# Layer 2's chunk inverses: four sequences on GpSimd inside the products stage, four on VectorE after it

## The edit

Where and when the blocks are inverted, and by which queue the first factors come.

The blocks of sequences 0 to 3 are read back in the products stage, after sequence 3, and inverted by GpSimd behind its last normalisation, two systems to a partition; they are stored before that stage ends. `invert_chunks` then treats sequences 4 to 7 alone, on VectorE, two systems to a partition. In the recurrence the first quarter's factors of sequences 4 to 7 are loaded by ScalarE's queue; all others stay on SyncE's.

```diff
# chunk_products
@@ sync
                         sp.dma_start(store.akv_dram[b, :, :, at:at + 32].rearrange("c s k -> s c k"),
                                      akv[32 * h:32 * h + 32, b % 2, n, :, :]).then_inc(akv_saved[b % 2], 16)
+                if b == HB - 1:
+                    sp.wait_ge(l_saved, HB * 64)
+                    sp.dma_start(early_l[:, :, :, :], first_half(store.l_dram)).then_inc(early_loaded, 16)
+            sp.wait_ge(early_done, 1)
+            sp.dma_start(first_half(t_dram), early_t[:, :, :, :]).then_inc(early_saved, 16)
+            sp.wait_ge(early_saved, 16)
             sp.wait_ge(l_saved, BATCH * 64)
@@ gpsimd
                 normal_x(b)
+            set_unit(pool, early_t)
+            pool.wait_ge(early_loaded, 16)
+            rows_off(pool, early_l, early_t, SYS, lambda size: outer[:, :, 0:size], early_done)
# both blocks call these now
+def set_unit(pool, t_sb):
+    pool.memset(t_sb[:, :, :, :], 0.0)
+    pool.drain()
+    pool.memset(t_sb[:, :, :, :].rearrange("p c s t -> p c (s t)")[:, :, 0:CHUNK * CHUNK:CHUNK + 1], 1.0)
+    pool.drain()
+def rows_off(eng, l_sb, t_sb, n, buf, done):
+    for j in range(CHUNK - 1):
+        shape = [P, n, j + 1, CHUNK - 1 - j]
+        size = shape[2] * shape[3]
+        out = buf(size).rearrange("p s (l i) -> p s l i", i=shape[3])
+        eng.tensor_tensor(out, l_sb[:, :, j:j + 1, j + 1:CHUNK].to_broadcast(shape),
+                          t_sb[:, :, 0:j + 1, j:j + 1].to_broadcast(shape), ALU.mult)
+        eng.drain()
+        rest = t_sb[:, :, 0:j + 1, j + 1:CHUNK]
+        eng.tensor_tensor(rest, rest, out, ALU.subtract)
+        eng.drain()
+    eng.sem_inc(done, 1)
# invert_chunks
-    SYS, MINE = 4, 3
+    SYS, HB = 2, BATCH // 2
-        outer_p = sb("outer_p", [P, 1, CHUNK * CHUNK // 4 + CHUNK])
-        outer = core.ps(name + "_outer", [P, MINE * 512], ctx=ctx)
+        outer = core.ps(name + "_outer", [P, SYS, 512], ctx=ctx)
+        late = lambda a: a[HB:BATCH].rearrange("b h (g c) s t -> (b h g) c s t", c=SYS)
-            rows_off(pool, MINE, 1, lambda n, size: outer_p[:, :, 0:size])
-            rows_off(dve, 0, MINE, lambda n, size: outer[:, :].rearrange("p (s k) -> p s k", s=MINE)[:, :, 0:size])
+            rows_off(dve, l_sb, t_sb, SYS, lambda size: outer[:, :, 0:size], done)
# chunk_recurrence
@@ sync
-            load(sp, range(BATCH))
+            load(sp, 0, range(HB))
+            for i in range(1, CHUNKS // PART):
+                load(sp, i, range(BATCH))
@@ scalar
+            load(act, 0, range(HB, BATCH))
```

More of the change, by code:

```diff
@@ L2634, with chunk_products @@
 CHUNKS = SEQ // CHUNK
-def chunk_products(core, name, A, store, table_rows):
+def chunk_products(core, name, A, store, table_rows, t_dram):
     nc = core.nc
@@ L2646, in chunk_products @@
     akv_saved = [core.sem(f"{name}_akv_saved{i}") for i in range(2)]
-    l_saved = core.sem(name + "_l_saved")
+    l_saved, early_loaded, early_done, early_saved = (core.sem(f"{name}_{n}") for n in (
+        "l_saved", "early_loaded", "early_done", "early_saved"))
+    SYS, HB = 2, BATCH // 2
     fetched = [core.sem(f"{name}_fetched{i}") for i in range(2)]
@@ L2668, in chunk_products @@
         vb = sb("vb", [P, SEQ])
+        early_l, early_t = sb("early_l", [P, SYS, CHUNK, CHUNK]), sb("early_t", [P, SYS, CHUNK, CHUNK])
+        outer = sb("outer", [P, SYS, CHUNK * CHUNK // 4 + CHUNK])
+        first_half = lambda a: a[0:HB].rearrange("b h (g c) s t -> (b h g) c s t", c=SYS)
         ps = core.ps(name + "_ps", [P, 8, 512], ctx=ctx)
@@ L3002, in invert_chunks @@
         l_sb, t_sb = sb("l", [P, SYS, CHUNK, CHUNK]), sb("t", [P, SYS, CHUNK, CHUNK])
-        outer_p = sb("outer_p", [P, 1, CHUNK * CHUNK // 4 + CHUNK])
-        outer = core.ps(name + "_outer", [P, MINE * 512], ctx=ctx)
+        outer = core.ps(name + "_outer", [P, SYS, 512], ctx=ctx)
+        late = lambda a: a[HB:BATCH].rearrange("b h (g c) s t -> (b h g) c s t", c=SYS)
         block = ctx.enter_context(nc.Block())
[L3007 to L3018, removed]
         @block.sync
         def _(sp):
-            sp.dma_start(l_sb[:, :, :, :], store.l_dram.rearrange("b h (g c) s t -> (b h g) c s t", c=SYS)).then_inc(loaded, 16)
+            sp.dma_start(l_sb[:, :, :, :], late(store.l_dram)).then_inc(loaded, 16)
             for b in range(BATCH):
@@ L3026, in _ @@
                   .then_inc(operands_loaded, 16)
-            sp.wait_ge(done, 2)
-            sp.dma_start(t_dram.rearrange("b h (g c) s t -> (b h g) c s t", c=SYS), t_sb[:, :, :, :]).then_inc(saved, 16)
+            sp.wait_ge(done, 1)
+            sp.dma_start(late(t_dram), t_sb[:, :, :, :]).then_inc(saved, 16)
             sp.wait_ge(operands_loaded, 16 * BATCH)
@@ L3033, in _ @@
         def _(pool):
[L3034 to L3037, removed]
+            set_unit(pool, t_sb)
             pool.sem_inc(started, 1)
-            pool.wait_ge(loaded, 16)
-            rows_off(pool, MINE, 1, lambda n, size: outer_p[:, :, 0:size])
         @block.vector
@@ L3069, in chunk_recurrence, with load @@
         COL_A, COL_U = 0, P
[L3071 to L3076, removed]
+        def load(eng, i, seqs):
+            for b in seqs:
+                for h in range(RHEADS):
+                    eng.dma_start(t_all[row4(b % 4), b // 4, PART * i:PART * i + PART, h, :],
+                                  t_dram[b, h, PART * i:PART * i + PART].rearrange("c s t -> s c t")).then_inc(t_loaded[i], 16)
         @block.sync
         def _(sp):
-            load(sp, range(BATCH))
+            load(sp, 0, range(HB))
+            for i in range(1, CHUNKS // PART):
+                load(sp, i, range(BATCH))
         @block.gpsimd
@@ L3334, in layer2_attention @@
             store.og = og
-            chunk_products(core, "l2p", A, store, TABLE_ROWS)
+            chunk_products(core, "l2p", A, store, TABLE_ROWS, t_dram)
             store.akv = core.sb("l2a_akv", [P, 2, CHUNKS, 3 * P], ctx=ctx)
```

## The program it belongs to

```python
def step(state, inp):
    qt, kt, vt, at, bt, ot = inp
    old = jnp.einsum('bhvk,bhk->bhv', state, kt)
    erase = jnp.einsum('bhv,bhk->bhvk', old, kt)
    write = jnp.einsum('bhv,bhk->bhvk', vt, kt)
    ...
    state = a4 * (state - b4 * erase) + b4 * write
    read = jnp.einsum('bhvk,bhk->bhv', state, qt)
    ...
final_state, outs = jax.lax.scan(step, state0, xs)
```

## Where the time went without the edit

| what | us |
|---|---|
| median of three runs (2878.94 to 2881.02) | 2880.6 |
| the profiled execution: its own time | 2880.43 |
| the profiled execution: its span | 2878.7 |
| the span's start to the load of the blocks to invert | 1517.7 |
| inversion, first multiply to issue of the store | 1527.2 to 1578.0 |
| first solve of the recurrence | 1601.0 |

### Its profile

How to read it: one execution, slowest core, us unless ns; L and a number is a source line. 1 busy time by engine, 2 the same in 40 slices (tenths; PEclk the granted TensorE clock), 3 DMA queues, 4 the chain that set the end, 5 groups by cost and what they waited for, 6 DMA issues and landing times. The chain is left out here.

```text
span 2878.7 us, 44520 instructions
## 1 busy us (share of the span) xinstructions
PE 2000.5 (69%) x15882; PEld 1162.5 (40%) x15901; DVE 1666.1 (58%) x4167; ACT 1090.9 (38%) x1713; POOL 1158.1 (40%) x1637
## 2 busy tenths in 40 slices
PE   3865362357997699957870663488277889489999
PEld 2430031243443467744550441366134444234444
DVE  5999946336654623336876466622266776545555
ACT  2768440005675023324540122022045557244444
POOL 4767610012311236646306430151543420177676
PEclk9985575678998799987775675589578999699999
DMA  3552020303220125542336200132333230052230
GB/s 86 124 137 89 0 89 3 64 10 42 34 38 1 35 81 179 179 115 45 60 50 155 32 4 2 30 105 74 59 52 51 42 46 3 2 132 43 60 62 11
DMA packets 197960, 174.77 MB, mean 61 GB/s; under 512 B 103210, under 2 KB 167500, under 8 KB 195436
## 3 DMA queue, kind: packets, MB, share of 16 engines
q1 hardware_dynamic: 181356, 127.21, 20.3%
q0 software_dynamic: 14656, 43.15, 5.1%
q10 hardware_dynamic: 1728, 1.57, 0.4%
HBM read 111.96 MB, written 39.26 MB: 53 GB/s over the span
## 5 line engine op out<-in xcount | busy, mean ns | idle before, releaser
L1452 ACT ACTIVATE l3a_pT<-l3a_ps_s 128x1024 f32<-128x1024 f32 x160 | 163.3, 1025 | 123.4 <-PE l3a_ps_s L1338 122.9
L983 ACT ACTIVATE l1a_pT<-l1a_ps_s 128x1024 f32<-128x1024 f32 x160 | 161.6, 1024 | 69.1 <-PE l1a_ps_s L898 68.2
L673 POOL TENSOR_TENSOR l3f_act<-l3f_act,l3f_wb 128x512 f32<-128x512 f32 x128 | 172.4, 1347 | 10.2
L1324 PE MATMUL l3a_ps_m<-l3a_kT,l3a_qT 57*128 57x384 bf16 (+3 forms) x512 | 130.4, 324 | 65.5 <-DMA l3a_qT<-l3a_mT 26.3
L631 DVE TENSOR_SCALAR l3f_gate<-l3f_ps_g,l3f_b 128x512 f32<-128x512 f32 x128 | 96.1, 751 | 131.8 <-PE l3f_ps_g L561 131.8
L613 ACT ACTIVATE l3f_up<-l3f_ps_u,l3f_b 128x512 f32<-128x512 f32 x128 | 88.0, 687 | 213.5 <-PE l3f_ps_u L564 213.5
L561 PE MATMUL l3f_ps_g<-xT,l3f_w 128*128 128x512 f32 x256 | 132.1, 598 | 11.0 <-DMA l3f_wb<-l3f_rows_dram 11.0
L3845 DVE SCALAR_TENSOR_TENSOR l1f_act<-l1f_ps_u,l1f_w,l1f_gate 128x256 f32<-128x256 f32 x132 | 63.8, 484 | 119.7 <-ACT l1f_gate L3823 119.7
L574 PE MATMUL l3f_ps_y<-l3f_act,l3f_w 128*128 128x512 f32 x256 | 131.4, 596 | 0.9 <-POOL l3f_act L673 0.8
L564 PE MATMUL l3f_ps_u<-xT,l3f_w 128*128 128x512 f32 x256 | 131.6, 596 | 0.0
L663 POOL TENSOR_SCALAR l3f_up<-l3f_up 128x512 f32<-128x512 f32 x128 | 78.6, 614 | 130.8 <-ACT l3f_up L613 129.2
(11 more groups left out here) (752 smaller groups left out, 5556.1 us busy)
## 6 DMA issues: line engine op xcount, KB each, us to landing
l3f_wb<-l3f_rows_dram SPq DMA_DIRECT2D x7, 2048.0 KB, 14.9
l0s_x_dram<-l0s_part SPq DMA_DIRECT2D x16, 384.0 KB, 2.6
l2a_akv_dram<-l2p_akv SPq DMA_DIRECT2D x96, 64.0 KB, 2.0
l2a_akv<-l2a_akv_dram SPq DMA_DIRECT2D x8, 768.0 KB, 19.9
l2f_w<-L_w SPq DMA_DIRECT2D x8, 768.0 KB, 4.3
l3a_kT<-l3a_part SPq DMA_DIRECT2D x96, 64.0 KB
table_y<-l1f_y SPq DMA_DIRECT2D x44, 128.0 KB, 1.8
l1a_qT<-l1a_q_turned SPq DMA_DIRECT2D x84, 64.0 KB
```

The costliest lines, as they stand in the source:

```text
L673: pool.tensor_tensor(act_out[:, s % RING, :], act_out[:, s % RING, :], wb[:, b % 2, e, :], ALU.mult)\
L983: act.activation(pT[:, g % 2, u, :, :], ps_s[:, n % 2, :, :], ACT.Exp, scale=SCALE)\
L1324: pe.matmul(ps_m[:, par, at:at + w], qT6[rows(par, k), i, p, t * P:(t + 1) * P], kT6[rows(par, k), i, p, 0:w], start=(at, p) == items[0][0 ...
L1452: act.activation(pT[:, g % 2, u, :, :], ps_s[:, n % 2, :, :], ACT.Exp, scale=SCALE)\
```

## Measured

The kernel needs nearly the same time, 0.16% less.

The changed kernel takes 2876.6 us (median of 20 runs, 2870.5 to 2882.3); the kernel before, on the same chips, 2881.1 us (20 runs). The ratio is 0.9984, with a 95% interval of 0.9976 to 0.9992: about 4.5 us less. The profiled execution took 2876.9 us, span 2875.1 us.

A forecast was written before the change was run, and what follows sets the result against it. The prediction saw a chain of stages that do not overlap, all on the path that sets the end. Its terms, +20 - 12 - 4 - 7 = -3 us, gave 2878 us, range 2861 to 2892.

The forecast's parts named there:

- a products stage that ends later: Products stage: GpSimd's inversion and the early store behind it were to end the stage near 1538, 20 us later.
- VectorE's smaller inversion: Late inversion after the products stage: VectorE's share falls from three systems to two, 50.8 to 39 us, 12 saved.
- smaller loads and stores: Around the late inversion: load, clearing and store of half the data were to save perhaps 4 us.
- the first factors: Start of the recurrence: 32 transfers issued one by one take 16.3 us; two queues should need 9 to 10, 7 saved.
- the band within 0.2%: Whole kernel: a time within 0.2% of the kernel before, chance 0.33, beside faster 0.41 and slower 0.26.
- GpSimd was to set the end of the products stage: Products stage: GpSimd, at 60% pace in the first 50 us beside VectorE, ends near 1532, not by 1508.
- GpSimd alone: GpSimd's inversion of two systems with VectorE nearly idle: 55 us, from 1.05 us per 512 elements plus 0.15 between instructions.
- That early finish of GpSimd: Products stage: GpSimd's inversion done by 1515 would give a kernel time of 2861 us, the low end of the range.

## Looking back

### Why the prediction was right in the number and wrong about the engine

The forecast was 2878 us with a gain of some 3 us; measured were 2876.6 us and 4.5 us, a ratio of 0.9984. The sum was +20 us for a products stage that ends later, -12 for VectorE's smaller inversion, -4 for smaller loads and stores, and -7 for the first factors. The gain lies in the band within 0.2%, which had been given a chance of 0.33, less than the 0.41 for a faster kernel.

**The main cause.** The measured gain is that of the two queues. With them alone, on the kernel before, the ratio was 0.9970 (0.9960 to 0.9981), 8.7 us less; the wait for the first factors falls from 16.3 to 8.9 us, because 32 transfers that were issued one by one are issued by two engines at once. With the split of the inversions alone it was 1.0008 (0.9999 to 1.0018): nothing to be had from the larger part of the change. The split takes 13.0 us from VectorE's inversion (50.8 to 37.8 us) and 6.5 us from load, clearing and store, and gives 19.3 us back at the end of the products stage in one trace, 21.8 us in two others. It thus came out even in the first and cost some 2 us in the others. Beside it the queues' 7.4 us leave, in a second trace of the whole change, a first solve 4.8 us earlier than before, close to the 4.5 us measured.

**The step that failed: GpSimd was to set the end of the products stage, with VectorE's products ending where they ended before.** GpSimd's end came out about as forecast, 72.1 us for its 62 instructions where the forecast had about 75, but by two errors that offset each other: alone they take 61.8 us and not 55, and beside VectorE GpSimd kept 86% of that pace (61.8 of 72.1) where the forecast gave it 60%. And VectorE's products themselves end 16.8 us later, and then the 12 saves of the last sequence, and behind them on the same queue the early store: it was issued 4.6 us after GpSimd was done. The forecast counted what VectorE costs GpSimd and not what GpSimd costs VectorE. That the +20 came out near 19.3 is luck: two delays of about the same length run side by side, GpSimd's and VectorE's.

**What holds VectorE up** was shown three ways. With GpSimd's arithmetic left out and all else kept, the kernel took 2858.8 us, 17.6 us less than the whole change. With GpSimd's arithmetic put after the products, its 62 instructions took 61.8 us instead of 72.1, and VectorE's products ended 240.9 us after the stage's first load instead of 253.8 (236.9 before). With GpSimd busy for 60.3 us but only writing, a product of two tiles in SBUF took 683 ns as before the change, against 1355 ns beside GpSimd's reads; copies stayed slow (1029 ns against 416). Products with an operand in PSUM, TensorE's result buffer, kept their 0.68 us throughout. The rule of the Trainium skill, page "SBUF — State Buffer", section "Who interferes with whom", that a GpSimd instruction which only writes doesn't contend with a two-input one, is borne out by these numbers.

**How much of the 16.8 us that is.** In the trace that shows them, all of it as far as its rows tell: in its last three sequences VectorE is busy for 66.4 us instead of 48.1, and it waits no longer for TensorE in the last one than before the change (2.14 us for its 16 matmuls, 2.18 before). Without GpSimd's arithmetic VectorE still ended 4.6 us later than before, but for other reasons: 3.7 us are longer waits for TensorE, which ran at 1.2 GHz all through the last sequence, where the kernel before had a granted clock of 0.99 and then 0.66 (3.78 against 2.09 us for the same 16 matmuls), and 0.8 us came from VectorE's instructions beside GpSimd's clearing of its tile. What changed the grant stays open.

**The other terms.** VectorE's inversion was forecast at 39 us and took 37.8. Load, clearing and store were forecast to save 4 us and saved 6.5: load 9.5 to 5.3 us, store 6.7 to 4.4. The first factors were forecast to save 7 us and saved 7.4. GpSimd alone was estimated at 55 us and takes 61.8: the single instruction of 512 elements (1.05 us) stood for all, but the subtracts are slower, 1.15 to 1.27 us at about that size. That early finish of GpSimd, which was to give 2861 us, was thus out of reach even without VectorE.

### What to carry to other kernels

Work moved to an idle GpSimd was not free for VectorE: price it in both directions, by the VectorE instructions beside it that read two SBUF tiles or copy within SBUF. Each of those may wait for a GpSimd instruction to end; here VectorE was busy for 18.3 us more beside 61.8 us of GpSimd's work. When an estimate says that an engine sets a stage's end, ask what else leaves the stage by the same queue. And where a stage begins by waiting for many small transfers issued one after the other, a second idle queue may be worth more than a rearrangement of the arithmetic: here it gave 8.7 us alone, more than the whole change did.

### What the runs showed of the hardware that was not expected

- The two engines hold each other up in turn: beside GpSimd's reads a 0.68 us product of VectorE lasts up to 1.66 us, and GpSimd's 1.10 us multiply 1.36 us. A copy of 16 elements a partition, 0.18 us alone, took 0.85 us on average.
- Of the two scans one was held: 1.20 us before, 1.74 us beside GpSimd's reads, 1.20 us beside its writes. The other, which also reads two SBUF tiles, kept 1.22 us.
- TensorE's clock in the last, sparse part of the stage differed between two executions of the changed kernel: 16 matmuls took 2.05 us in one and 3.78 us in the other. The 32 products behind them took 7.06 us in all six traces with the early inverses' code and 5.57 or 5.56 us in the two with the products stage as it was before. What decides it is not shown.
